# Sparse experts: the place of the turned copy in ScalarE's step and of the gated product in VectorE's

### What does this kernel compute?

```python
x = hidden_states.reshape(-1, h)                     # 1024 rows, h = 256
routing_weights, selected = jax.lax.top_k(x @ gate_w, 8)
routing_weights = jax.nn.softmax(routing_weights, axis=-1)
order = jnp.argsort(selected.reshape(-1))
hidden_sorted = jnp.repeat(x, 8, axis=0)[order]      # rows of one expert together
gate = jax.lax.ragged_dot(hidden_sorted, gate_proj_w, group_sizes)   # 256 -> 96
up = jax.lax.ragged_dot(hidden_sorted, up_proj_w, group_sizes)
down = jax.lax.ragged_dot(jax.nn.silu(gate) * up, down_proj_w, group_sizes)   # 96 -> 256
out = down[unsort].reshape(-1, 8, h)
out = jnp.sum(out * routing_weights[..., None], axis=1)
```

### What was edited?

In ScalarE's step the copy of the turned rows moves from second to last place. In VectorE's step the gated product moves from last to first place. The loop indices, the waits and all operations stay.

```diff
@@ def scalar():
         for k in range(ns + 12):
             if 8 <= k < ns + 8:
                 scalar_gate(k - 8)
-            if 4 <= k < ns + 4:
-                scalar_turn(k - 4)
             if k >= 12:
                 scalar_out(k - 12)
             if 9 <= k < ns + 9:
                 scalar_hidden(k - 9)
             e = FIRST + k - 4
             if FIRST + 8 <= e < E7:
                 w7.scalar_high(e)
+            if 4 <= k < ns + 4:
+                scalar_turn(k - 4)
@@ def vector():
         for k in range(ns + 10):
+            if 8 <= k < ns + 8:
+                vector_gated(k - 8)
             if 5 <= k < ns + 5:
                 vector_turn(k - 5)
             if k >= 10:
                 vector_low(k - 10)
             if 7 <= k < 7 + 4 * batches:
                 vector_meta(k - 7)
             e = FIRST + k - 5
             if FIRST + LOWS <= e < E7:
                 w7.vector_low(e)
-            if 8 <= k < ns + 8:
-                vector_gated(k - 8)
```

### Where does the old version spend its time?

One profiled execution on the slowest core, in us unless ns is written; L12 is line 12 of the kernel. 1 busy time (PEld: TensorE's weight loads), 2 busy tenths in 40 slices (PEclk: granted clock), 3 DMA queues, 4 the chain that ended last, 5 costly groups with the idle time before them and its releaser, 6 DMA issues.

```text
span 662.9 us, 14129 instructions
## 1 busy us (share of the span) xinstructions
PE 608.3 (92%) x4960; PEld 508.9 (77%) x4964; DVE 508.0 (77%) x1498; ACT 426.5 (64%) x1149; POOL 380.5 (57%) x531
## 2 busy tenths in 40 slices
PE   3999979998889978998999999999899999999993
PEld 2987868776568964477888888777689999999761
DVE  6395479899965777967556878877888999999477
ACT  3635567957945348867776666555246999999610
POOL 6615856884720022743554387877742777777754
PEclk9999998999979999999999999999899999999988
DMA  8999121300020015006900021164464999998493
GB/s 307 339 291 303 77 59 64 129 1 1 2 51 1 2 25 214 2 1 209 356 28 1 10 74 63 64 200 148 156 203 157 321 320 320 314 313 274 164 373 124
DMA packets 47681, 100.49 MB, mean 152 GB/s; under 512 B 7381, under 2 KB 27942, under 8 KB 46228
## 3 DMA queue, kind: packets, MB, share of 16 engines
q1 hardware_dynamic: 40356, 82.33, 36.6%
q0 software_dynamic: 7248, 17.18, 7.0%
HBM read 60.04 MB, written 43.12 MB: 156 GB/s over the span
## 4 chain that ended last, share of the span: by engine, by line
PE 56%; DVE 22%; ACT 8%; issue 5%; POOL 5%; DMA 3%; DVEq 0%; POOLq 0%; SPq 0%; ACTq 0%
PE bank L351 10%; PE bank L353 10%; PE bank L352 10%; PE bank L2640 3%; PE bank L2668 3%; PE bank L3660 3%; PE bank L2658 2%; ACT p6n L2704 2%; DVE st L384 2%; PE bank L1371 1%; POOL hl L1238 1%; PE bank L1358 1%; DMA rw<-rows_out 1%; PE bank L2648 1%; DVE HN L404 1%
## 5 line engine op out<-in xcount | busy, mean ns | idle before, releaser
L3873 POOL DMA_INDIRECT rows_out<-ye,di x87 | 94.6, 1087 | 40.1 <-ACT ye L3750 20.0
L3325 POOL DMA_INDIRECT slots_in<-row,si x64 | 67.1, 1049 | 21.1 <-issue 17.0
L2704 ACT ACTIVATE p6n<-sc6n,mn6n 128x128 f32<-128x128 f32 x128 | 50.3, 395 | 39.7 <-DVE mn6n L2749 39.7
L2807 POOL TENSOR_SCALAR p6n<-p6n,ri6n 128x128 f32<-128x128 f32 x120 | 44.3, 386 | 47.3 <-DVE ri6n L2763 47.0
L351 PE MATMUL bank<-x7h,w7h 128*96 128x192 f32 x232 | 62.9, 271 | 0.0
L353 PE MATMUL bank<-x7h,w7l 128*96 128x192 f32 x232 | 58.7, 253 | 0.0
L352 PE MATMUL bank<-x7l,w7h 128*96 128x192 f32 x232 | 58.4, 252 | 0.0
L398 POOL TENSOR_TENSOR rs<-ve,neghalf 128x2 f32<-128x2 f32 x32 | 23.4, 732 | 60.3 <-DVE ve L392 59.9
L351 PE MATMUL bank<-w7h,h7h 96*128 96x256 f32 x164 | 48.5, 296 | 4.8 <-DVE h7l L3438 2.6
L3148 DVE TENSOR_TENSOR w7l<-w7f,w7h 128x640 fp32r<-128x640 f32 x60 | 49.0, 817 | 2.4 <-ACT w7h L3143 1.8
L3143 ACT CAST w7h<-w7f 128x640 fp32r<-128x640 f32 x64 | 47.1, 739 | 0.0
(11 more groups left out here) (475 smaller groups left out, 2214.0 us busy)
## 6 DMA issues: line engine op xcount, KB each, us to landing
w7f<-in_w SPq DMA_DIRECT2D x64, 320.0 KB, 4.5
xe<-slots_in SPq DMA_DIRECT2D x29, 432.0 KB, 5.6
slots_in<-zt SPq DMA_DIRECT2D x7, 1728.0 KB, 18.3
rows_out<-zt SPq DMA_DIRECT2D x8, 1024.0 KB, 10.8
rw<-rows_out SPq DMA_DIRECT2D x4, 2048.0 KB, 8.5
w0raw<-in_w SPq DMA_DIRECT2D x3, 768.0 KB, 12.2
wo<-in_w_o SPq DMA_DIRECT2D x1, 2048.0 KB, 10.4
raw<-in_w SPq DMA_DIRECT2D x2, 704.0 KB
```

The lines of the kernel that those rows point to most:

```text
L2704: a = A.activation(m.p6n[q % 5][:, i, :], m.sc6n[q % 3][:, i, :], ACT.Exp, bias=m.mn6n[q % 5][:, i:i + 1], scale=-1.0, accum_out=m.su6n[q ...
L2807: a = G.tensor_scalar(p, p, m.ri6n[q % 5][:, i:i + 1], 1.0, ALU.mult, ALU.mult)
L3325: G.indirect_dma_start(out=m.buf_in, out_offset=bass.IndirectOffsetOnAxis(ap=m.si7[:, t, j:j + 1], axis=0), in_=m.row7[:, t, :], in_offset ...
L3873: G.indirect_dma_start(out=m.buf_out, out_offset=bass.IndirectOffsetOnAxis(ap=m.di7[:, q:q + 1], axis=0), in_=m.ye7[q % NY][:], in_offset= ...
```

### What were the times without the change?

| what | value |
|---|---|
| median of three runs | 664.98 us (664.16 to 665.01) |
| the profiled execution's own time | 664.75 us |
| its span in the profile | 662.9 us |
| TensorE busy | 608.3 us, 92% of the span |
| VectorE busy | 508.0 us, 77% |
| ScalarE busy | 426.5 us, 64% |
| GpSimd busy | 380.5 us, 57% |
| chain that ended last | TensorE 56%, VectorE 22%, ScalarE 8%, issue 5%, GpSimd 5%, DMA 3% |

### What was predicted before the run?

The prediction took TensorE as the limit of the changed stretch, with a change of 0 over 58 steps, and GpSimd's scatters as setting the end. Allowing 0.4 us of gain, 664.98 - 0.4 gave 664.6 us, range 662.7 to 666.5 us.

### Faster or slower?

The kernel now needs 2.6% more time.

The changed kernel takes 682.18 us (median of 9 runs, 677.82 to 687.39) against 664.45 us (10 runs) before in runs taken beside it. The ratio is 1.026, 95% interval [1.023, 1.030]: slower by 17.7 us. The profiled execution took 678.13 us, with a span of 676.3 us, against 664.75 and 662.9 us before. The clock granted to TensorE explains little of this. In the sparse stretch it was 1.00 before and after, and executions whose mean clock over the whole was the same, 0.982, took 663.22 to 665.24 us before and 678.81 to 680.24 us after. The medians of these differ by 15.7 us, so by this estimate about 2 of the 17.7 us go with a lower mean clock, down to 0.973, in other executions of the changed kernel.

What follows compares the result with a forecast made beforehand.

Steps and rivals of the forecast that it cites:

- The scatters run back to back at one per 1.29 us, and rows that come earlier mostly wait or let them catch up.: GpSimd's tail: scatters lag the scaled rows by over 3 us, so rows coming earlier gain at most 0.4 us.
- TensorE waits for nobody: Changed stretch: TensorE is the limit, busy for the whole 10 us window, at 2.14 us a step.
- its sum over 58 steps is 0: TensorE in the changed stretch: reordering inside a step makes it neither gain nor lose time, 0 us over 58 steps.
- The handover from gate to gated product to low half: VectorE's step: low half of the turned rows ends 0.86 us before TensorE overwrites its bank, against 2.15 us before.
- The case named for slower: Handovers and ScalarE's lag eat the 0.86 us; TensorE loses perhaps 0.1 us a step, giving 670.8 us; slower had chance 0.22.

### Why was the prediction wrong?

The forecast was 664.6 us, 0.4 us less than before; the changed kernel took 682.18 us. The main cause of the 17.7 us: GpSimd's 87 scatters of the output rows became slower, 1342 ns each instead of 1087, because more of them ran into VectorE's subtraction that makes the low half of the expert weights, and GpSimd became the limit of the sparse stretch. With that one subtraction replaced by an equally long reduction with a single SBUF input (the low half is then not computed), and all else as in the changed kernel, the scatters took 983 ns and the kernel 662.38 us, against 663.65 us for the kernel before beside it.

- **The scatters run back to back at one per 1.29 us, and rows that come earlier mostly wait or let them catch up.** This is the step that failed. The 1.29 us (0.98 us and a gap of 0.30) was taken as a property of the scatter, and what the new order would do to the scatters' own duration was put at nothing, without a reason. It was 255 ns for each, 22.2 us in all. The trace before had already shown that the duration varies: 20 of its 87 scatters took longer, up to 2.02 us, and the mean was 1.09. Four steps of TensorE, 8.56 us, carry six scatters. At 1.09 + 0.30 us these need 8.3 us; at the 1.34 + 0.30 us of the changed kernel they need 9.8 us, more than the four steps last.

- **TensorE waits for nobody, and its sum over 58 steps is 0.** Right for the first 51 us, in which TensorE was busy for all of 51.00 us, and wrong behind them: it lost 9.3 of the next 82 us. It waited 8.9 us for the low half of the turned rows. That wait was the end of a queue that began elsewhere: scatters late, ScalarE waiting 21.7 us for a free row buffer (3.9 before), VectorE waiting 24.7 us for the gate (0.2 before), TensorE last. With the single-input reduction TensorE's wait was 0.4 us, as before the change.

- **The handover from gate to gated product to low half, said to leave 0.86 us to spare.** This was right in mechanism and nearly in size. A step after the change, in 10 us in which TensorE was busy throughout, shows it:

```profile
561.40 0.40 ACT L3735 ACTIVATE sg<-bank 96x192 f32<-96x192 f32 x1
...
561.83 0.35 DVE L3817 TENSOR_TENSOR h<-bank,sg 96x192 f32<-96x192 f32 x1
...
562.10 0.54 DVE L3778 TENSOR_TENSOR x7l<-bank,x7h 128x384 fp32r<-128x384 f32 x1
...
563.35 0.49 PE L3660 MATMUL bank<-ident,xe 128*128 128x128 f32 x3
```

  The low half ends at 562.64 and the transposes begin at 563.35: 0.71 us to spare. The case named for slower, that handovers eat this slack at 0.1 us a step (670.8 us), is not what happened: with the single-input reduction the same handover ran at no loss. That the kernel became slower, to which the forecast gave a chance of 0.22, came by another way than the one it named.

- **What decides that a scatter is held.** A scatter that begins while the weight subtraction has more than 0.2 us to run ends 0.84 to 0.90 us after that subtraction ends; the 15 that began with 0.19 us or less left, in the traces before and after together, took 0.98 to 1.04 us. The Trainium skill, in "SBUF — State Buffer", section "Who interferes with whom", says that a VectorE instruction with two SBUF inputs contends with a GpSimd instruction that reads SBUF, and that a reduction does not. By that rule, the trace agrees: of 37 scatters that began during the subtraction in the changed kernel 29 took over 1.05 us, and of 47 that began during the reduction none did. The scatter takes both its rows (`ye`) and their numbers (`di`) from SBUF. Sixteen more scatters of the changed kernel began up to 0.48 us ahead of the subtraction and were held until behind it; all but one of the sixteen began while `h7l` ran or within 0.16 us of it, which also has two SBUF inputs. In the kernel before, 29 began 0.01 to 0.55 us ahead of the subtraction and took no more than 1.02 us. What decides between these two is not settled.

- **Why they meet more often.** VectorE used to run on from the weight subtraction almost without waiting (0.2 us in all ahead of the gated product). With the gated product first it stops there for the gate. In the run with the single-input reduction, where no queue builds up, it stops for 12.7 us in all; that much is due to the order itself. In the changed kernel it is 24.7 us, so about half of that wait follows from the late scatters. The stop shifts VectorE's next two-input operations later against the scatters, which begin about 1.2 us (0.86 + 0.30) behind the end of the subtraction that held the one before. Adding only such a wait to the kernel before, with every operation in its old place, gave 1264 ns a scatter and a ratio of 1.021. Each half of the change alone did the same: moving only ScalarE's copy gave 1239 ns and a ratio of 1.018, moving only VectorE's gated product 1328 ns and 1.033. That the wait is enough for most of the loss is shown; that the exact loss follows from the meeting of the two patterns in time is argued from the timelines.

### What carries over to other kernels?

Before reordering an engine that does not limit the time, look at the spread of the durations of every engine beside it, not only at waits: here a scatter took 0.98 us or about 1.6 us by turns because something held it, and a change of phase changed how often. Look also at how much room such an engine has: before the change, GpSimd's scatters and the gaps between them already filled 120.4 of 124.4 us. Where GpSimd issues indirect transfers this near its capacity, count VectorE's operations with two SBUF inputs as its competitors. What a wait costs depends on what it moves: the new order cost nothing when VectorE's operation on the weights had one SBUF input, and 17.7 us when it had two.

### What did the runs show of the hardware?

- An indirect scatter from GpSimd (128 rows of 1 KB) took 0.98 us when not held, and up to 2.14 us when held by VectorE's 128x640 subtraction with two SBUF inputs. The subtraction was not lengthened by it: 817 ns on average before, 813 after.
- Every scatter of over 1.05 us, 20 before the change and 48 after, ended 0.84 to 0.90 us after the end of a VectorE operation with two SBUF inputs.
- A reduction over an axis of one element, 128x640, took 806 ns against 813 for the subtraction, and none of the 47 scatters that began during it took over 1.05 us.
- A queue hides the loss for long: the first scatter began at 503.99, and TensorE's windows show no loss up to 545, while the eight row buffers filled. By then ScalarE had waited 1.3 of its 21.7 us for a free one.
